# Two heads of a pair in separate partition halves, score matmuls on 64 rows of the array

## The chip, the core and the metric

The program runs on one core of a Trainium2 chip. A core has TensorE (PE, the 128x128 matmul array), VectorE (DVE), ScalarE (ACT), GpSimd (POOL) and SyncE (SP, which here only issues DMAs), each with its own instruction stream. They meet through semaphores. SBUF has 128 partitions; TensorE reads its two operands from SBUF, contracts over the partitions and writes to PSUM, which has 8 banks. The metric is the device time of one launch in microseconds (us).

## What is computed

A macaron stack of six blocks on x of 16 sequences, 256 positions, 128 features (float32). The parts the change touches are the score products of four attention stages, 16 heads of 8 features each:

```python
# L0_ffn (twice):   full attention
scores = einsum('bhqd,bhkd->bhqk', q, k) / sqrt(8);  attn = softmax(scores)
# L0_attn (once):   causal, with a linear position bias (slope per head)
scores = einsum('bhqd,bhkd->bhqk', q, k) * scale - slopes * rel, masked where k > q
# L1_attn (once):   a band of 64 keys around each query
```

Each is followed by the product with v, the division by the row sums, an output projection and a residual sum. Between them stand mixture-of-experts stages, which the change does not touch.

## The kernel before

`macaron` runs ten phases one after the other, with a barrier between them: full attention, experts, causal attention, full attention, experts, routing, experts, band attention, experts, final sum. The four attention phases are one function, `attention_phase` (L691), called with a `Kind`: "full" (phases 0 and 3), "causal" (phase 2), "band" (phase 7).

**Operands of the scores.** q and k are float32 and are cut into three bfloat16 parts each (`part`). The score of a head is a sum of six products of such parts, 6 x 8 = 48 rows of contraction (`PART_ROWS`, L49). Two heads make a pair; q of both heads lies in one tile, `c.q`, in rows 0 to 47 and 48 to 95. The k of head 0 of the pair has its 48 rows and zeros in the other head's rows, and the other way round (`c.k[:, r, par]`), so a matmul over 96 rows gives the score of one head. Rows 96 to 107 (`POS_ROW`) hold the position bias (zero but for causal), rows 108 and 109 (`MAX_ROW`) the negated row maxima of the two heads. These rows of `c.q` and `c.k` are loaded once a phase from `qpos` and `kpos` (L750 to L754), before SP's loop.

**Two passes.** `first` (L1019) computes the scores with queries on the partitions, one step for each of 16 (half of the queries, pair u): two matmuls, one for each head, into bank 4 or 5, and DVE takes the maximum over the keys (L1002). The maxima `m` are rounded, turned by PE (L1096), negated by ACT into `mT` (L831) and copied by SP into rows 108 and 109 of `c.q` (L761). `second` (L1038) computes the scores again with keys on the partitions, 110 rows of contraction, so that the maximum is already taken off; one unit for each of 8 pairs: four matmuls, two heads by two halves of the keys. ACT takes the exponential (L839), and `values` (L1058, L1071) multiplies with v in tiles of 128x32 of the array, four heads at a time.

**The loop.** Every engine runs `body(i, r)` for i = 0 to 20, a software pipeline over the 16 sequences with three buffers. In turn i PE does, in 16 steps s: `first` of sequence i-2 in each step; `second` in every even step, for the last three units of sequence i-4 and then the first five of sequence i-3; `values` in steps 3, 7, 11 and 15; and in between the other matmuls: after step 0 the q/k projection of sequence i-1 (L1113), in step 2 the turning of the maxima, in step 3 and 5 the routing (L526, L544), then the v projection (L1137), the turning of the outputs (L1157, L1164), the output projection (L1169), the routing counts (L607 to L611) and the turning of the next input (L1182).

**From the projection to the operands.** In turn i ACT copies q and k of sequence i-1 out of PSUM (L859) and takes the first part (L866); POOL makes the other two (L805 to L809); SP writes the parts to DRAM (L770), waits for that, and loads them back into `c.q` and `c.k` in twelve DMAs (L780, L784), six for each head of the pair: 24, 16 and 8 rows of q and of k. `first` of that sequence, in step 0 of turn i+1, waits for all twelve (`operands_in`). SP's order within a turn is: the copy of the maxima (sequence i-3), the write of the parts, the twelve loads (sequence i-1).

## Time and profile before

| | us |
|---|---|
| median of 3 runs | 3200.44 |
| lowest, highest run | 3185.12, 3201.99 |
| span of the profiled execution | 3246.0 |
| PE busy in it | 2263.9 (70%) |
| DVE busy | 1590.7 (49%) |
| ACT busy | 950.1 (29%) |
| POOL busy | 837.8 (26%) |

The full phases lie at about 20 to 490 us and 1070 to 1540 us of the span, the causal one at 620 to 1065, the band one at 2230 to 2790. Times in rows are from the span's start. An engine's busy share says nothing by itself: what a stage is worth is read from the wait that ends last in it. Matmuls are pipelined, so the records overlap: the pace of a stream is read from the distance between starts, not from the length of a record. A float32 matmul shows as two records. SPq is SP's queue of DMA issues; the time of a row there is that of the issue, not of the transfer.

### The profile page before, as it was taken

How to read it: one execution, taken by the hardware profiler on the slowest of the kernel's cores; microseconds unless marked ns; L12 is line 12 of the kernel's file. 1: busy time of each engine (PE TensorE's matmuls, PEld its weight loads, DVE VectorE, ACT ScalarE, POOL GpSimd, SP SyncE). 2: the span in 40 equal slices, each digit the busy share in tenths (PEclk: the TensorE clock that was granted, in tenths of full speed). 3: DMA queues.
4: the chain of work that ended last, by engine and by line, in shares of the span. 5: the costliest groups of instructions: out<-in, count | busy, mean ns of one | idle time of the engine just before them, and what ended most of it. 6: DMA issues, size and time to landing. Idle time of an engine off the chain costs nothing. (4 is left out here: it accounts for less than half of the span.)

```text
span 3246.0 us, 59606 instructions
## 1 busy us (share of the span) xinstructions
PE 2263.9 (70%) x17948; PEld 1564.3 (48%) x17949; DVE 1590.7 (49%) x4901; ACT 950.1 (29%) x1692; POOL 837.8 (26%) x1157
## 2 busy tenths in 40 slices
PE   2778777657788477777761199994677777699970
PEld 0444445445666244444541056663565566366650
DVE  3666653244454266664335354443465565444443
ACT  0444542223344144454220022221233323122210
POOL 3333320122220233332017500002334442100006
PEclk9888888878898588888885599997788888799995
DMA  4111101111111111110123211111122121111113
GB/s 139 48 53 55 53 24 43 45 56 52 51 58 36 36 53 52 53 51 25 45 58 94 66 43 39 38 39 50 60 66 63 62 63 42 39 38 39 39 43 91
DMA packets 191607, 170.45 MB, mean 53 GB/s; under 512 B 23944, under 2 KB 168736, under 8 KB 191160
## 3 DMA queue, kind: packets, MB, share of 16 engines
q1 hardware_dynamic: 174048, 139.20, 13.8%
q0 software_dynamic: 13056, 27.29, 2.9%
q10 hardware_dynamic: 4352, 2.10, 0.2%
q8 instruction: 77, 1.26, 0.2%
q14 instruction: 74, 0.61, 0.1%
HBM read 102.66 MB, written 65.27 MB: 52 GB/s over the span
## 5 line engine op out<-in xcount | busy, mean ns | idle before, releaser
L1002 DVE TENSOR_REDUCE m<-ps 128x2 f32<-128x512 f32 (+2 forms) x1024 | 603.3, 604 | 607.2 <-PE ps L1016 311.5
L839 ACT ACTIVATE prob<-ps 128x1024 f32<-128x1024 f32 (+2 forms) x512 | 455.1, 889 | 591.5 <-PE ps L1016 304.7
L1013 PE MATMUL ps<-k,q 96*128 96x256 bf16 (+2 forms) x2048 | 431.7, 293 | 275.5 <-DMA k<-parts 240.2
L1508 PE MATMUL ps<-w,xT 128*128 x980 | 489.3, 616 | 53.2 <-issue 47.6
L1391 DVE COPY hidT<-ps 128x512 f32<-128x512 f32 x284 | 196.3, 691 | 462.7 <-PE ps L1523 462.7
L1016 PE MATMUL ps<-mask,idb 128*128 128x128 bf16 (+1 forms) x2048 | 384.3, 252 | 8.2 <-issue 8.2
L1013 PEld LDWEIGHTS ps<-k,q 96*128 96x128 bf16 (+1 forms) x2048 | 216.2, 111 | 356.2 <-DMA k<-parts 161.3
L1013 PE MATMUL ps<-q,k 110*128 110x256 bf16 (+2 forms) x2048 | 375.6, 282 | 4.1 <-issue 2.2
L1533 PE MATMUL ps<-w,hidT 128*128 x2272 | 300.8, 275 | 2.6 <-DVE y L1398 2.3
L1071 PE MATMUL ps<-prob,v 128*32 128x256 f32 (+4 forms) x4608 | 279.3, 372 | 7.1 <-ACT oT L847 4.8
L1414 ACT ACTIVATE sg<-ps 128x512 f32<-128x512 f32 x206 | 123.0, 597 | 544.7 <-PE ps L1508 544.7
L1533 PEld LDWEIGHTS ps<-w,hidT 128*128 128x128 f32 x2272 | 276.1, 192 | 3.9 <-issue 3.9
L1508 PEld LDWEIGHTS ps<-w,xT 128*128 128x128 f32 x980 | 167.2, 194 | 172.7 <-issue 172.1
L1013 PEld LDWEIGHTS ps<-q,k 110*128 110x128 bf16 x2048 | 215.1, 109 | 66.8 <-issue 33.2
L1016 PEld LDWEIGHTS ps<-mask,idb 128*128 128x128 bf16 x2048 | 225.6, 110 | 19.1 <-issue 13.7
L675 POOL DMA_INDIRECT rows<-rows,s_idx x192 | 192.1, 1001 | 78.7 <-issue 46.3
L805 POOL TENSOR_TENSOR rest<-qk,part 128x512 f32<-128x512 f32 x64 | 74.3, 1160 | 517.8 <-ACT part L866 517.8
L1071 PEld LDWEIGHTS ps<-prob,v 128*32 128x32 f32 x4608 | 126.8, 121 | 106.8 <-issue 56.7
L338 POOL COPY y_idx<-posn 128x4 int32 (+1 forms) x48 | 8.8, 183 | 653.5 <-POOLq L279 640.9
L1523 PE MATMUL ps<-idf,hid 128*128 128x128 f32 x1136 | 172.2, 275 | 2.0 <-DVE hid L1402 2.0
L1523 PEld LDWEIGHTS ps<-idf,hid 128*128 128x128 f32 x1136 | 134.6, 142 | 68.8 <-issue 60.4
L1570 POOL DMA_INDIRECT A<-outs,posn x64 | 60.8, 951 | 389.8 <-PEq L1550 370.6
(178 smaller groups left out, 2884.9 us busy)
## 6 DMA issues: line engine op xcount, KB each, us to landing
parts<-part SPq DMA_DIRECT2D x128, 192.0 KB
x_in<-rows SPq DMA_DIRECT2D x284, 64.0 KB
outs<-y SPq DMA_DIRECT2D x284, 64.0 KB, 1.5
q<-parts SPq DMA_DIRECT2D x128, 96.0 KB
k<-parts SPq DMA_DIRECT2D x128, 96.0 KB
q<-parts SPq DMA_DIRECT2D x128, 64.0 KB
k<-parts SPq DMA_DIRECT2D x128, 64.0 KB
w<-in_w SPq DMA_DIRECT2D x16, 432.0 KB
```

Of the source, the lines that this page charges most:

```text
L675: nc.gpsimd.indirect_dma_start(out=c.rows[:, :], out_offset=bass.IndirectOffsetOnAxis(ap=self.idx[:, t, k:k + 1], axis=0), in_=self.rows[: ...
L805: split.step(nc.gpsimd.tensor_tensor(rest[:, 0, :, :], qk[:, :, :], part[:, 0, :, :], ALU.subtract))
L839: nc.scalar.activation(prob[:, unit % 4, :, 0:kind.width], second_ps[unit % 2][:, :, 0:kind.width], ACT.Exp, scale=SCALE).then_inc(exp_don ...
L1002: ins = nc.vector.reduce_max(m[:, qt, :, u], first_ps[s % 2][:, 0:2 * count].rearrange("p (h k) -> p h k", h=2), AX)
L1013: nc_ins = nc.tensor.matmul(out, lhsT, rhs, start=True, stop=mask is None)
L1016: nc_ins = nc.tensor.matmul(out[:, at[0]:at[1]], c.idb[:, :], cols_, start=False, stop=True)
L1071: ins = nc.tensor.matmul(pv_ps[32 * g:32 * g + 32, to:to + count], c.v[:, rb, kt, 4 * j + g, :], prob[:, (2 * j + g // 2) % 4, g % 2, at:a ...
L1391: nc.vector.tensor_copy(hidT[:, k % 2, :], hT_ps[k % 2]).then_inc(h_taken.sem, 1)
L1414: ins = nc.scalar.activation(sg[:, (k + 1) % 2, :], up_ps[(k + 1) % 2][0], ACT.Silu)
L1508: ins = nc.tensor.matmul(up_ps[(k + 1) % 2][w], xT[:, (k + 1) % 2, :], c.w[:, bass.ds(e * stride + w * FF, FF)], start=True, stop=bool(layer))
L1523: ins = nc.tensor.transpose(hT_ps[k % 2][:, f * P:(f + 1) * P], hid[:, k % 2, f * P:(f + 1) * P], c.idf[:, :])
L1533: ins = nc.tensor.matmul(y_ps[:, 0:D], hidT[:, (k - 1) % 2, f * P:(f + 1) * P], c.w[:, bass.ds(e * stride + (ups * FF + f * D), D)], start ...
```

## The change

The rows are laid out anew: head 0 of a pair has partitions 0 to 63, head 1 has 64 to 127. Each half holds 48 rows of parts, 6 of position bias and 2 for the maxima (`POS_ROW` 48, `MAX_ROW` 54, `SCORE_K` 56, each counted from the start of the half). For the full kind (`tiled`) a score matmul takes only its head's half: 48 rows in `first`, 56 in `second`, in one 64x128 tile of the array. The causal and band kinds still take both halves in one matmul, over 118 or 112 rows in `first` and 120 in `second`.

A step of `first` now does one head (h = s % 2) for two pairs (u, u + 1) and not two heads for one pair, so bank 4 only holds head 0 and bank 5 head 1; the write of the maxima follows. In `second` the loop over the halves of the keys is now outside, the loop over heads inside, so that consecutive matmuls alternate between the heads. The copy of `mT` becomes two DMAs, one for each head; the constants are loaded in twelve DMAs a phase in place of six.

```diff
--- before.py
+++ after.py
@@ -47,8 +47,9 @@
 W1_PIECE = (EXPERTS + 1) * W1 // SEQS
 B0 = FF + D
 PART_ROWS = 6 * HD
-POS_ROW = 2 * PART_ROWS
-MAX_ROW = POS_ROW + 12
+HALF = P // 2
+POS_ROW = PART_ROWS
+MAX_ROW = POS_ROW + 6
 SCORE_K = MAX_ROW + 2
 
 SHARED_BLOCKS = (0, TILES)
@@ -109,6 +110,7 @@
                      "causal": [(0, 0, 256, True), (1, 128, 128, False)],
                      "band": [(0, 0, 160, True), (1, 96, 64, False), (1, 160, 96, True)]}[name]
         self.score_k1 = MAX_ROW if self.causal else POS_ROW
+        self.tiled = self.full
 
         self.combine_at, self.normalise_at = (8, 14) if self.band else (4, 11)
 
@@ -727,7 +729,7 @@
         v_done, v_taken = ph.count("v_done", 1), ph.count("v_taken", 1)
         first_done, first_max = ph.count("first_done", 16), ph.count("first_max", 16)
         max_steps = ph.chain("max_steps", 3 if kind.band else 1)
-        mT_done, mT_taken, max_in = ph.count("mT_done", 1), ph.count("mT_taken", 1), ph.count("max_in", 16)
+        mT_done, mT_taken, max_in = ph.count("mT_done", 1), ph.count("mT_taken", 1), ph.count("max_in", 32)
         em_done = ph.count("em_done", 1)
         second_done, exp_done = ph.count("second_done", 8), ph.count("exp_done", 8)
         pv_done, pv_taken = ph.count("pv_done", 4), ph.count("pv_taken", 2)
@@ -747,10 +749,12 @@
 
             load = 0
             for r in range(DEEP):
-                for dst, src in ((c.q[POS_ROW:MAX_ROW, r, :, :], t["qpos"][int(kind.causal)]),
-                                 (c.k[POS_ROW:SCORE_K, r, :, :, :], t["kpos"][int(kind.causal)])):
-                    sp.dma_start(dst.bitcast(U16), src).then_inc(consts.sem, 16)
-                    load += 1
+                for par in range(2):
+                    at = HALF * par
+                    for dst, src in ((c.q[at + POS_ROW:at + MAX_ROW, r, :, :], t["qpos"][int(kind.causal), par]),
+                                     (c.k[at + POS_ROW:at + SCORE_K, r, :, :, :], t["kpos"][int(not kind.tiled) + int(kind.causal), par])):
+                        sp.dma_start(dst.bitcast(U16), src).then_inc(consts.sem, 16)
+                        load += 1
             sp.wait_ge(consts.sem, 16 * load)
 
             def body(i, r):
@@ -758,7 +762,9 @@
                 if live(b):
 
                     sp.wait_ge(mT_taken.sem, mT_taken.after(b))
-                    sp.dma_start(c.q[MAX_ROW:MAX_ROW + 2, rb, :, :], mT[:, :]).then_inc(max_in.sem, 16)
+                    for par in range(2):
+                        at = HALF * par + MAX_ROW if kind.tiled else HALF + MAX_ROW + par
+                        sp.dma_start(c.q[at:at + 1, rb, :, :], mT[par * PAIRS:(par + 1) * PAIRS, :]).then_inc(max_in.sem, 16)
                 b, rb = i - 1, (r - 1) % DEEP
                 if live(b):
 
@@ -773,7 +779,7 @@
                     if begun(b - DEEP):
                         sp.wait_ge(second_done.sem, second_done.after(b - DEEP))
                     for par in range(2):
-                        row = PART_ROWS * par
+                        row = HALF * par
                         for count in (3, 2, 1):
 
                             src = c.parts[rb, 0, 0:count, par]
@@ -992,15 +998,15 @@
                     b = i - 2
                     if live(b):
 
-                        qt, u = s // 8, s % 8
+                        qt, h, u = s // 8, s % 2, s % 8 // 2 * 2
                         count = keys(qt)[1]
                         dve.wait_ge(first_done.sem, first_done.after(b, s + 1))
                         if s == 0:
 
                             if begun(b - 1):
                                 dve.wait_ge(max_steps.sem, max_steps.after(b - 1))
-                        ins = nc.vector.reduce_max(m[:, qt, :, u],
-                                                   first_ps[s % 2][:, 0:2 * count].rearrange("p (h k) -> p h k", h=2), AX)
+                        ins = nc.vector.reduce_max(m[:, qt, h, u:u + 2],
+                                                   first_ps[h][:, 0:2 * count].rearrange("p (u k) -> p u k", u=2), AX)
                         ins.then_inc(first_max.sem, 1)
                     if s == 15 and rt and live(i - 4):
                         rt.moments(nc, dve, i - 4)
@@ -1016,23 +1022,27 @@
                     nc_ins = nc.tensor.matmul(out[:, at[0]:at[1]], c.idb[:, :], cols_, start=False, stop=True)
                 return nc_ins
 
+            def half(h, n):
+
+                return slice(HALF * h, HALF * h + n) if kind.tiled else slice(0, HALF + n)
+
             def first(b, rb, s):
 
-                qt, u = s // 8, s % 8
+                qt, h, u = s // 8, s % 2, s % 8 // 2 * 2
                 lo, count = keys(qt)
                 if s == 0:
                     pe.wait_ge(operands_in.sem, operands_in.after(b))
                 if not isinstance(b, int) or 16 * b + s > 1:
                     pe.wait_ge(first_max.sem, first_max.after(b, s - 1))
-                kr = kind.score_k1
-                for h in range(2):
+                rows = half(h, kind.score_k1)
+                for v in range(2):
                     mask = None
                     if kind.causal:
                         mask = ((count - P, count), c.mask[:, 0:P])
                     if kind.band:
                         mask = ((0, 160), c.mask[:, 2 * P + 160 * qt:2 * P + 160 * (qt + 1)])
-                    ins = score(first_ps[s % 2][:, h * count:(h + 1) * count], c.q[0:kr, rb, u, qt * P:(qt + 1) * P],
-                                c.k[0:kr, rb, h, u, lo:lo + count], mask)
+                    ins = score(first_ps[h][:, v * count:(v + 1) * count], c.q[rows, rb, u + v, qt * P:(qt + 1) * P],
+                                c.k[rows, rb, h, u + v, lo:lo + count], mask)
                 ins.then_inc(first_done.sem, 1)
 
             def second(b, rb, u):
@@ -1041,8 +1051,9 @@
                     pe.wait_ge(max_in.sem, max_in.after(b))
                 if not isinstance(b, int) or 8 * b + u > 1:
                     pe.wait_ge(exp_done.sem, exp_done.after(b, u - 1))
-                for h in range(2):
-                    for kt in range(2):
+                for kt in range(2):
+                    for h in range(2):
+                        rows = half(h, SCORE_K)
                         lo, count = kind.queries[kt]
                         mask = None
                         if kind.causal:
@@ -1051,8 +1062,8 @@
                             mask = ((0, 160), c.mask[:, 2 * P + 320 + 160 * kt:2 * P + 320 + 160 * (kt + 1)])
                         at = kind.at[kt]
                         ins = score(second_ps[u % 2][:, h, at:at + count],
-                                    c.k[0:SCORE_K, rb, h, u, kt * P:(kt + 1) * P],
-                                    c.q[0:SCORE_K, rb, u, lo:lo + count], mask)
+                                    c.k[rows, rb, h, u, kt * P:(kt + 1) * P],
+                                    c.q[rows, rb, u, lo:lo + count], mask)
                 ins.then_inc(second_done.sem, 1)
 
             def values(b, rb, j):
@@ -1700,16 +1711,17 @@
     first = 2.0 ** (-2.0 ** (-(math.log2(HEADS) - 3)))
     slopes = (np.array([first * first ** n for n in range(HEADS)]).astype(f32) / f32(SCALE)).astype(f32)
     pos = np.arange(SEQ)
-    qpos = np.zeros((2, 12, PAIRS, SEQ), f32)
-    kpos = np.zeros((2, 14, 2, PAIRS, SEQ), f32)
-    kpos[:, 12, 0], kpos[:, 13, 1] = 1.0, 1.0
+    qpos = np.zeros((2, 2, 6, PAIRS, SEQ), f32)
+    kpos = np.zeros((3, 2, 8, 2, PAIRS, SEQ), f32)
+    for par in range(2):
+        kpos[0, par, 6, par] = 1.0
+        kpos[1:, 1, 6 + par, par] = 1.0
     for par in range(2):
         s = slopes[par::2]
-        r = 6 * par
-        qpos[1, r:r + 3] = thirds(np.ascontiguousarray(np.broadcast_to(s[:, None], (PAIRS, SEQ))))
-        kpos[1, r:r + 3, par] = -pos.astype(f32)
-        qpos[1, r + 3:r + 6] = thirds(s[:, None] * pos[None, :].astype(f32))
-        kpos[1, r + 3:r + 6, par] = 1.0
+        qpos[1, par, 0:3] = thirds(np.ascontiguousarray(np.broadcast_to(s[:, None], (PAIRS, SEQ))))
+        kpos[2, par, 0:3, par] = -pos.astype(f32)
+        qpos[1, par, 3:6] = thirds(s[:, None] * pos[None, :].astype(f32))
+        kpos[2, par, 3:6, par] = 1.0
     out = {
         "x": i["L0_attn_x"].reshape(-1, D), "bc": bc, "col": col, "wqkv": wqkv, "wo": wo, "gw": gw, "w0": w0, "w1": w1,
         "b0": np.concatenate([i["L0_ffn_b1"], i["L0_ffn_b2"]], axis=1), "idf": ident, "idb": half(ident),
```

## Rows read from the trace of the kernel before

**Rows 1.** Who waited for whom, 100 to 450 us: total us, times, longest.

```profile
PE ps L1013 <- DMA k<-parts: 43.8, 14, 6.2
```

**Rows 2.** The same, 1130 to 1500 us.

```profile
PE ps L1013 <- DMA k<-parts: 53.7, 15, 10.1
```

**Rows 3.** Timeline of PE, one turn: start, length, line, operation, count, idle time before.

```profile
306.29 0.60 PE L1013 MATMUL ps<-k,q 96*128 96x256 bf16 x2 [3.17 <-DMA k<-parts]
306.69 1.91 PE L1113 MATMUL ps<-nT,wqkv 128*128 128x256 f32 x4
308.39 0.64 PE L1013 MATMUL ps<-k,q 96*128 96x256 bf16 x2
...
316.11 0.60 PE L1013 MATMUL ps<-q,k 110*128 110x256 bf16 x4
...
328.88 0.60 PE L1013 MATMUL ps<-q,k 110*128 110x256 bf16 x4
331.73 0.39 PE L1013 MATMUL ps<-k,q 96*128 96x256 bf16 x2 [2.25 <-DMA k<-parts]
```

**Rows 4.** Timeline of ACT, POOL and SP in that turn.

```profile
308.80 0.84 ACT L859 ACTIVATE qk<-ps,col 128x256 f32<-128x256 f32 x2 [4.12 <-PE ps L1113]
...
310.47 1.15 POOL L805 TENSOR_TENSOR rest<-qk,part 128x512 f32<-128x512 f32 x1 [5.66 <-ACT part L866]
...
312.92 1.16 POOL L809 TENSOR_TENSOR part<-rest,part 128x512 bf16<-128x512 f32 x1 [0.18 <-POOL part L806]
...
310.67 0.65 SPq L761 DMA_DIRECT2D q<-mT  x1
314.18 0.92 SPq L770 DMA_DIRECT2D parts<-part  x2
317.02 0.73 SPq L780 DMA_DIRECT2D q<-parts  x1
```

**Rows 5.** DMA queues, 324.5 to 331 us: packets, MB, share of 16 engines.

```profile
q1 hardware_dynamic: 128, 0.40, 15.8%
```

**Rows 6.** Timeline of PE, first and last landing in phase 0.

```profile
57.07 0.61 PE L1013 MATMUL ps<-k,q 96*128 96x256 bf16 x2 [14.51 <-DMA k<-parts]
...
429.87 0.61 PE L1013 MATMUL ps<-k,q 96*128 96x256 bf16 x4 [2.07 <-DMA k<-parts]
```

**Rows 7.** Who waited for whom, 700 to 1020 us (causal phase).

```profile
PE ps L1013 <- DMA k<-parts: 46.3, 12, 7.0
```

**Rows 8.** Timeline of PE around value matmuls, at full and at half clock.

```profile
321.10 0.60 PE L1013 MATMUL ps<-q,k 110*128 110x256 bf16 x4
321.54 0.60 PE L1013 MATMUL ps<-k,q 96*128 96x256 bf16 x4
322.07 1.07 PE L1071 MATMUL ps<-prob,v 128*32 128x256 f32 x16
323.08 0.66 PE L1157 MATMUL ps<-idf,oT 128*128 128x128 f32 x4
...
310.08 1.03 PE L1013 MATMUL ps<-q,k 110*128 110x256 bf16 x4
310.91 1.06 PE L1013 MATMUL ps<-k,q 96*128 96x256 bf16 x4
311.90 1.94 PE L1071 MATMUL ps<-prob,v 128*32 128x256 f32 x16
```

**Rows 9.** Windows: us, PE, PEld, DVE, ACT, POOL busy, clock, DMA share, GB/s.

```profile
306.30:309.00 2.70, 2.70 (x8) 1.64 (x8) 1.28 (x4) 0.20 (x1) 0.00 (x0) 0.50 0.00 0
```

**Rows 10.** L1113: min/median/max ns in phase 0; then busy us, mean, 100 to 410.

```profile
L1113 PE MATMUL ps<-nT,wqkv x60: 378/634/636, 57.5 to 407.3; 128*128 128x256 f32 x60
...
L1113 PE MATMUL ps<-nT,wqkv 128*128 128x256 f32 x52 | 20.5, 537 | 0.0
```

**Rows 11.** Constant loads of all phases: issue ns min/median/max.

```profile
L752 SPq DMA_DIRECT2D q<-in_qpos x12: 312/360/399, 23.3 to 2231.3; - x12
```

**Rows 12.** Who waited for whom on SP, 30 to 60 us.

```profile
SPq L770 <- DMA k<-in_kpos: 2.6, 1, 2.6
```

## The prediction

> **What bounds the kernel now.** The change touches the four attention phases, and only the two full ones (phases 0 and 3) change the shape of their matmuls, so I first read who waits for whom in the steady part of each full phase. TensorE (PE) waits there for the loaded operands of the next sequence, 14 times in 350 us of phase 0 [rows 1] and 15 times in 370 us of phase 3 [rows 2]: once in every turn of the loop. Then I read one turn in order of time. PE finishes the previous turn with four score matmuls at 328.88 (done at 329.48) and stands still until 331.73, when the operands land [rows 3]. So PE has 2.25 us to spare in this turn; the mean wait is 43.8 / 14 = 3.1 us [rows 1].
>
> What makes the operands late is a loop through the DMA, not PE's load. One turn, from landing to landing, 306.29 to 331.73, is 25.44 us, and its pieces follow one another without a gap over 0.2 us [rows 3, 4]: the first score matmuls and the q/k projection L1113 on PE, 306.29 to 308.60, 2.31 us; the ScalarE (ACT) copies up to 310.47; the three-way split on GpSimd (POOL) to 314.08, 3.6 us; the two writes to DRAM, issued at 314.18, until the first load is issued at 317.02, 2.84 us; the twelve loads from 317.02 to 331.73, 14.71 us. PE holds 2.31 of 25.44 us of this loop. The loads' last 6.5 us run at 15.8% of sixteen engines [rows 5], two and a half engines' worth: their pace is their own. Over phase 0 the landings at 57.07 and 429.87 [rows 6] are 15 turns apart, 24.85 us each. The causal phase has the same wait, 12 times in 320 us [rows 7].
>
> **The change part by part**, against the profiled execution's 3246.0 us. That is 1.4% above the median of the runs shown, 3200.44, so I scale at the end by 0.986. There are 15 turns in each full phase in which first(0) is followed by L1113: 30 turns.
>
> Concurrent pairs. `second` now alternates the halves, so two of its four matmuls may run at once. Four take 0.44 us at the full clock (321.10 to 321.54) and 0.83 us at half (310.08 to 310.91) [rows 8]. Halved, a unit gives 0.22 or 0.42 us; with some three of a turn's eight units in the slow stretch at its start, that is about 3 x 0.42 + 5 x 0.22 = 2.4 us of PE time per turn. `first` puts both matmuls of a step in one half, so they stay in line. All of this lies ahead of the 2.25 to 3.1 us wait for the loads: worth nothing on the path while the loads are late. What is late next, if the cover went, is PE itself.
>
> Changes of array shape. No row shows a 64-row tile. The nearest rows are the value matmuls L1071, which use 128x32 tiles. Four score matmuls take 0.44 us when more of their kind follow and 0.53 us when L1071 follows: 0.09 us to enter. Sixteen L1071 take 1.01 us to the next instruction, while L1113 streams its 2 x 256 float32 columns in 1.70 us at half clock (306.69 to 308.39 [rows 3]), 0.85 us at full, and eight value sums of 256 columns, four at a time, are as many: an estimate of 0.16 us at most to leave. At half clock entering costs 0.99 - 0.83 = 0.16 us [rows 8]. I take 0.12 us fast and 0.16 us slow for each change of shape; the bounds are 0 and 0.25 us (entry and exit of a value group together). Counting PE's order by the code, a turn has 10 changes now (four value groups, one transpose of the maxima) and 27 after, since every full-array instruction between two score groups makes two. The 17 new ones cost 17 x 0.12 to 0.16 = 2.0 to 2.7 us of PE time per turn, which cancels the pairs' 2.4. PE's spare time stays about where it is. The Trainium skill, TensorEngine Tiling (Array Packing), section Tiling Modes, says that a change of mode, not only of tile, drains the engine; it speaks against this change, and the 0.09 to 0.16 us above agree with it for 128x32 tiles, but no row here shows it for 64 rows.
>
> One of the new changes is on the loop: first(0) to L1113, after a wait, mostly at the low level (the granted clock is 0.50 there [rows 9]; half clock is 1.2, full 2.4 GHz). So 30 x 0.16 = **+4.8 us**; bounds 0 and 30 x 0.25 = 7.5. A gain is excluded: both matmuls of first(0) are in one half and run one after the other as before.
>
> Clock on the loop. L1113's records last 378 to 636 ns with a median of 634, and 537 ns in the mean [rows 10]: most turns run it at half clock, some faster. Four records a turn: all at half clock would cost 4 x 0.097 x 30 = +12 us, all at full clock would give 4 x 0.158 x 30 = -19 us. It hangs on how long PE idles before the landing, and by the sums above that stays: I take 0 and keep both ends.
>
> Copy of the maxima, q from mT. One DMA becomes two, in all four attention phases; the issue takes 0.65 us on SP (310.67 [rows 4]). Behind it on SP stands the write of the parts at 314.18, so 2.86 us are free there. The PE work that waits for it (second, unit 0) starts at 316.11 [rows 3], 4.8 us after the present issue ends. ACT's next mT waits for it a turn later. Taken as 0; without that cover, in the last turns where no load is waited for, 0.65 us once per phase: bounds 0 and +2.6.
>
> Constants. Six loads become twelve at each attention phase's start, of about 0.36 us each on SP [rows 11]: 2.2 us more. In phase 0 alone something waits for them: the write of the first parts, 2.6 us [rows 12]. They stand behind the load of the first experts' weights on the same queue (`load_phase`), so their end may not move at all: bounds 0 and +2.2, I take **+1.2**. In the other phases the trace has no such wait.
>
> Tails. After the last landing of a full phase nothing is waited for from DRAM, and 19 units of `second` run. Gain at most 2 x 19 x 0.22 = 8.4 us if shape changes were free, loss at most 2 x 19/8 x 17 x 0.12 = 9.7 us if pairs did not overlap: I take 0, bounds -8 and +10.
>
> Nothing else. The operand loads keep their number, bytes and sources; only the second head's rows move from 48 to 64. The maximum over `first` reads as many columns and writes two neighbours instead of two strided words. The causal and band phases keep number, columns and array shape of their matmuls (full array, 118 to 120 rows instead of 108 to 110); only their order changes.
>
> Sum: 4.8 + 1.2 = +6 us, 3252 in the profiled execution, times 0.986: **3206 us**.
>
> **The rivals.**
> Slower, by shape changes: if one costs more than (2.25 + 2.4) / 17 = 0.27 us, PE uses up its spare time and replaces the loads as the bound in every steady turn of the full phases. At 0.4 us: 17 x 0.4 - 2.4 - 2.25 = 2.15 us a turn, and 0.4 on the loop: 30 x 2.55 = 77 us, 3282. Against it: the dearest entry and exit of a value group together is 0.25 us [rows 8].
> Slower, by the clock: PE starts each turn at 0.50 [rows 9] and runs fast from about 316 us on (four score matmuls at 316.11 take 0.60 us, as at 321.10 [rows 3, 8]). If half-used rows or the gaps at shape changes make the clock rise later, each us of delay costs 0.5 us of PE time; from a delay of 4.5 us on, the spare 2.25 us are gone. A delay of 8 us costs 1.75 x 30 = 52 us: 3257. For it: the rise takes some 10 us even now. Against it: PE has as much to do as before.
> Faster, PE was the bound: then the pairs' 2.4 us a turn would come off, 30 x 2.4 = 72 us, 3135. Against it: the wait in every turn [rows 1, 2]. The Trainium skill, TensorE: Matmul & The Clock Gate, Part 3, gives nearly full overlap for row tiles; that is the most this rival could use.
> Faster, by the clock on the loop: all L1113 fast, -19 us, 3187.
> Not what it says: the halves run in line. Then PE loses the 2.4 us and keeps the 2.0 to 2.7 of shape changes; the wait for the loads shrinks to 0 to 1 us and the time hardly moves, 3206 to 3216. It counts with the forecast.
>
> **How the numbers follow.** Chances: forecast (with the halves in line) 0.70; slower by shape changes 0.08; slower by the clock 0.10; PE the bound 0.05; faster loop clock 0.07. Low ends together give -27 us, high ends +34 us, and they will not all meet; 3180 to 3232 holds the forecast, the faster loop clock and the mildest slow cases, and leaves out some 0.2. A measurement tells about 0.5%, 16 us, from no change: faster (under 3184) 0.05 + half of 0.07 + 0.03 = 0.12; slower (over 3216) most of 0.18 and some of the forecast's upper end = 0.19; same 0.69.
>
> **What would show it.** Right: the wait for the operands stays in every turn of both full phases, at 2 to 4 us; the turn stays within 0.3 us of 24.85; the second matmul of each pair in `second` starts almost with the first, and the gap before L1113 grows by 0.1 to 0.2 us. Wrong: no such wait is left (PE is the bound), the loads take another time than 14.7 us because the second head's rows moved, or the clock stays at 0.50 past the middle of a turn.

## The result, and the profile after

| | before | after |
|---|---|---|
| median, us | 3197.76 | 3222.16 |
| ratio to before, 95% interval | | 1.0086, 1.0060 to 1.0113 |
| span of the profiled execution | 3246.0 | 3228.7 |
| PE busy in it | 2263.9 | 2249.2 |

The changed kernel is slower, by 24 us in the medians; the ratio of the runs is 1.0086, which is 27 us, and its interval is clear of 1. The time lies in the range (3180 to 3232), but on the other side of the 0.5% bound: "within 0.5%" was forecast as likeliest, with a sum of +6 us.

The two spans must not be compared. The profiled execution of before has an unusually long band phase, 562 us against 516 to 525 us in every other execution below that does not move the projection; that alone is some 40 us, and the stretch after it is another 7 us longer. So the stages are compared one by one. Lengths of the four attention phases, from the first instruction of each to the first of the next phase in the trace, one execution each:

| us | full (0) | causal | full (3) | band |
|---|---|---|---|---|
| before | 472.4 | 449.2 | 473.6 | 561.9 |
| after | 485.0 | 457.4 | 486.2 | 518.7 |

Each full phase is 12.6 us longer, the causal one 8 us. The stretches between the attention phases agree within 1 us. These are single executions, and the profiled one of after was the slowest of its four runs (3230.38 us): in three other executions whose full phases are on the full array (e7, e8, e9 below) these last 469 to 472 and 465 us, and the causal phase lasts 444 us in e4, which leaves it as it was.

First, who waited for whom on PE, after, 100 to 450, 1130 to 1500 and 700 to 1020 us (total us, times, longest):

```profile
PE ps L1019 <- DMA k<-parts: 44.9, 13, 5.8
...
PE ps L1019 <- DMA k<-parts: 56.1, 14, 9.2
...
PE ps L1019 <- DMA k<-parts: 52.5, 12, 6.8
```

These answer to [rows 1, 2, 7]. The wait for the operands is still there in nearly every turn: 44.9 / 13 = 3.5 us and 56.1 / 14 = 4.0 us, against 43.8 / 14 = 3.1 and 53.7 / 15 = 3.6 us. The loads still set the turn. So what was lost in these turns must lie on the loop through the DMA, and not in PE's load. One turn of after, PE, from landing to landing (start, length, line, operation, count, idle time before):

```profile
338.17 0.60 PE L1019 MATMUL ps<-k,q 48*128 48x256 bf16 x2 [4.62 <-DMA k<-parts]
338.70 2.08 PE L1124 MATMUL ps<-nT,wqkv 128*128 128x256 f32 x4
340.71 0.60 PE L1019 MATMUL ps<-k,q 48*128 48x256 bf16 x2
...
342.27 0.61 PE L1019 MATMUL ps<-q,k 56*128 56x256 bf16 x4
342.67 0.64 PE L1019 MATMUL ps<-k,q 48*128 48x256 bf16 x4
343.24 1.93 PE L1082 MATMUL ps<-prob,v 128*32 128x256 f32 x16
...
353.33 0.39 PE L1019 MATMUL ps<-q,k 56*128 56x256 bf16 x4
353.56 0.39 PE L1019 MATMUL ps<-k,q 48*128 48x256 bf16 x4
353.87 1.07 PE L1082 MATMUL ps<-prob,v 128*32 128x256 f32 x16
...
363.93 0.39 PE L1019 MATMUL ps<-k,q 48*128 48x256 bf16 x2 [2.46 <-DMA k<-parts]
```

And ACT, POOL and SP's queue of issues in that turn:

```profile
340.99 0.84 ACT L865 ACTIVATE qk<-ps,col 128x256 f32<-128x256 f32 x2 [5.81 <-PE ps L1124]
...
342.67 1.16 POOL L811 TENSOR_TENSOR rest<-qk,part 128x512 f32<-128x512 f32 x1 [8.84 <-ACT part L872]
...
342.86 1.41 SPq L767 DMA_DIRECT2D q<-mT  x2
346.39 0.93 SPq L776 DMA_DIRECT2D parts<-part  x2
349.26 0.76 SPq L786 DMA_DIRECT2D q<-parts  x1
```

Beside [rows 3, 4] the loop can be read piece by piece. Landing to the start of ACT's copies: 340.99 - 338.17 = 2.82 us, before 308.80 - 306.29 = 2.51 us. ACT to POOL 1.68 us (before 1.67), POOL to the write 3.72 (3.71), write to the first load 2.87 (2.84), first load to the next landing 14.67 (14.71). Only the first piece grew, by 0.31 us, and it is the only one that PE works in. It starts with first(0) and L1124, and the projection starts 0.53 us after first(0) where it was 0.40.

The pairs do overlap. Four matmuls of a unit of `second` take 0.40 us at half clock (342.27 to 342.67) and 0.23 us at full (353.33 to 353.56), against 0.83 and 0.44 [rows 8].

The granted clock, by windows over both steady stretches, before and then after (columns as in [rows 9]):

```profile
100.00:450.00 350.00, 272.73 (x2265) 166.13 (x2266) 227.09 (x668) 168.38 (x232) 121.95 (x197) 0.85 0.15 50
1130.00:1500.00 370.00, 291.08 (x2350) 176.43 (x2350) 239.35 (x694) 175.72 (x241) 128.28 (x208) 0.83 0.15 50
```

```profile
100.00:450.00 350.00, 275.34 (x2218) 133.37 (x2220) 223.37 (x657) 165.13 (x228) 121.76 (x197) 0.79 0.15 51
1130.00:1500.00 370.00, 278.71 (x2186) 134.06 (x2185) 232.94 (x669) 162.80 (x226) 130.94 (x214) 0.75 0.15 51
```

Of the two levels (1.2 and 2.4 GHz), a mean of 0.85 and 0.83 puts 30 and 34% of the time at the low one; at 0.79 and 0.75 it is 42 and 50%.

### The profile page after: what moved, and what is told of

Same layout as the page of the kernel before. It is cut to its first block and busy times, and to the rows that moved or that the text cites. A ratio compares the mean times of both kernels' runs of the same rounds, so it can differ in the third digit from the quotient of the medians.

```text
span 3228.7 us, 59672 instructions
## 1 busy us (share of the span) xinstructions
PE 2249.2 (70%) x17926; PEld 1471.4 (46%) x17949; DVE 1597.7 (49%) x4901; ACT 949.1 (29%) x1692; POOL 836.9 (26%) x1157
## 5 line engine op out<-in xcount | busy, mean ns | idle before, releaser
L1019 PE MATMUL ps<-k,q 48*128 48x256 bf16 (+2 forms) x2048 | 405.6, 302 | 329.1 <-DMA k<-parts 298.0
L1019 PEld LDWEIGHTS ps<-k,q 48*128 48x128 bf16 (+2 forms) x2048 | 183.1, 110 | 424.6 <-DMA k<-parts 193.1
L1022 PE MATMUL ps<-mask,idb 128*128 128x128 bf16 (+1 forms) x2048 | 369.7, 246 | 0.0
L1019 PE MATMUL ps<-q,k 56*128 56x256 bf16 (+3 forms) x2048 | 313.7, 291 | 6.1 <-DMA q<-mT 5.9
L1082 PE MATMUL ps<-prob,v 128*32 128x256 f32 (+4 forms) x4608 | 300.5, 393 | 7.7 <-ACT oT L853 5.8
L1019 PEld LDWEIGHTS ps<-q,k 120*128 120x128 bf16 (+1 forms) x2048 | 141.3, 103 | 90.3 <-issue 64.9
```

Source lines behind the costliest of these rows:

```text
L1019: nc_ins = nc.tensor.matmul(out, lhsT, rhs, start=True, stop=mask is None)
L1022: nc_ins = nc.tensor.matmul(out[:, at[0]:at[1]], c.idb[:, :], cols_, start=False, stop=True)
L1082: ins = nc.tensor.matmul(pv_ps[32 * g:32 * g + 32, to:to + count], c.v[:, rb, kt, 4 * j + g, :], prob[:, (2 * j + g // 2) % 4, g % 2, at:a ...
```

## The experiments

**Theory**: the loop through the DMA still bounds, and its PE piece grew, by the change of shape between first(0) and the projection and by the low clock at the landing. **Rivals**: the cost is not the tile but what came along (constants, copies, order, rows); or PE has become the bound, and pairs or their lack decide.

**e1, the new layout on the full array.**

```diff
-        self.tiled = self.full
+        self.tiled = False
```

> The changed kernel with the new rows, the new order of first and second and all the new DMAs, but score matmuls over both halves (the whole array) in the full kind too. Theory A (the loss is the 64-row tile itself: a shape change between first(0) and the projection on the loop, and PE's clock rising later in each turn, which slows the projection): the full phases go back to those of before, 484 and 486 us to some 473, the stretch from landing to projection from 0.48 to 0.33 us, and the time to 3198 to 3206 (the rest is the constants in phase 0 and whatever the causal phase lost). Theory B (the loss is what comes beside the tile: twelve constant loads, two copies of the maxima, rows at 64, new order): stays at 3222.

Measured: 3212.25 us, ratio 1.0035 (1.0022 to 1.0048). So of 1.0086 some 0.0051, 16 us, is the tile, and 0.0035, 11 us, came along with it. By the intervals the tile's part is 7 to 26 us; e2 below, which has the tile too, lies 0.0055 above e1. In the full phases its clock is as before (0.85 and 0.84), and so is the start of a turn.

**e2, the loop over heads outside again in `second`**, after otherwise.

```diff
-                for kt in range(2):
-                    for h in range(2):
+                for h in range(2):
+                    for kt in range(2):
```

> The changed kernel with the loops of second turned back (heads outside), so that two matmuls in a row mostly use the same half. Theory A (the loads are the bound in the full phases, PE's savings lie under the wait): PE needs up to 2 us more a turn, the wait for the operands shrinks to 1 to 2 us, and the time stays at 3222 within 8 us; it may even fall a little, if a shorter wait keeps the clock up for the projection. Rival C (PE is the bound): 2.4 us x 30 turns more, 3290.

Measured: 3230.39 us, 1.0090 (1.0070 to 1.0110), no different from after. But it did not take the pairs away. Timeline of PE, e2, at half and then at full clock:

```profile
345.36 0.61 PE L1019 MATMUL ps<-q,k 56*128 56x256 bf16 x4
345.76 0.64 PE L1019 MATMUL ps<-k,q 48*128 48x256 bf16 x4
346.33 1.93 PE L1082 MATMUL ps<-prob,v 128*32 128x256 f32 x16
...
361.49 0.42 PE L1019 MATMUL ps<-q,k 56*128 56x256 bf16 x4
361.74 0.38 PE L1019 MATMUL ps<-k,q 48*128 48x256 bf16 x2
...
363.95 0.40 PE L1019 MATMUL ps<-q,k 56*128 56x256 bf16 x4
364.18 0.38 PE L1019 MATMUL ps<-k,q 48*128 48x256 bf16 x2
```

A unit takes 0.23 to 0.25 us at full clock here too, where two matmuls of one head follow each other in the program. At half clock the eight matmuls of a unit and two steps, in the program's order head 0, 0, 1, 1, 0, 0, 1, 1, take 0.97 us to the next group, as in after (342.27 to 343.24). In line they would take 8 x 0.21 us (0.83 / 4 [rows 8]); with only neighbours of different heads side by side, five times 0.21 us, 1.04 us. So two matmuls of one head in a row do not hold up the other head's. How that comes about is not shown, as the trace does not name the head of a record. So e2 says nothing on what the pairs are worth; it says that the order of heads does not matter.

**e3 and e4, the clock at the landing.** Ahead of PE's wait for the operands, in each steady turn of the full phases, eight matmuls of 512 columns whose result is thrown away; nothing of the computation is left out. e3 on after, e4 on before.

```diff
+                    if s == 0 and kind.full and live(i - 2) and begun(i - 3):
+                        pe.wait_ge(first_max.sem, first_max.after(i - 2, -1))
+                        for _ in range(8):
+                            nc.tensor.matmul(first_ps[0][:, 0:512], c.idb[:, :], c.mask[:, 0:512], start=True, stop=True)
```

> The changed kernel with eight more full-array bfloat16 matmuls of 512 columns (on constants, their result is thrown away) in each turn of the full phases, between the last score group of a turn and the wait for the operands; 1.7 us at full clock, 3.4 at half. Theory A (low clock on the loop): the wait is filled, the projection runs at full clock in nearly every turn (from start to the ACT copy 1.33 in place of 2.0 us on average), a turn is shorter by 0.6 to 0.8 us, 30 turns, 3222 - 20 = 3202, unless the added matmuls delay the scores. Rival B: the loop does not feel PE's clock, 3222 or, where the added matmuls outlast the wait, slower.

> The kernel before with the same eight added matmuls. Theory A: projection from 1.81 and 1.85 to 1.33 us on average and first(0) at full clock, so 0.5 to 0.6 us a turn less, 30 turns, 3198 - 16 = 3182, clearly faster than before. Rival B: 3198. It also gives a second execution of the untouched causal and band phases.

Measured: e3 3209.27 us, 1.0042 (1.0022 to 1.0063); e4 3184.98 us, 0.9944 (0.9924 to 0.9964). More work on PE makes both faster, by 13 and 15 us in the medians (before was 3200.19 in these runs): PE's work there is free, and a higher clock is the likely gain. It is the case of the Trainium skill, TensorE: Matmul & The Clock Gate, Part 1, HAM oscillation: a loop that waits for a DMA in every turn loses its clock in every turn. The traces here agree in part: without added work 12 to 24 of 28 landings are at half clock (the table below), not all. Where in the kernel the gain lies is not shown: e4's full phases, 470 and 464 us in its one trace, are no shorter than those of e7 to e9 (469 to 472 and 465 us). The gain is the same for both kernels, and the difference between them is still 24 us. So the clock at the landing alone does not explain the change's cost. The waits of e3 and of e4, 100 to 450 us:

```profile
PE ps L1019 <- DMA k<-parts: 30.7, 10, 5.5
```

```profile
PE ps L1013 <- DMA k<-parts: 31.0, 14, 5.8
```

e4 still waits in all 14 turns; in e3 some four turns have no wait left, PE itself is late there. e4's granted clock in the two stretches is 0.91 and 0.91, e3's 0.85 and 0.83 with the same added work: in the kernel with the halves the clock stays low for longer in the rest of the turn.

**e11, the change of shape on the loop.** After, but the first step of a full phase's turn takes head 1 and runs over 112 rows of the full array (the other head's rows are zero in k). The number of changes of shape stays; this one now lies ahead of the landing.

```diff
-                rows = half(h, kind.score_k1)
+                rows = half(h, kind.score_k1) if s or not kind.full else slice(0, HALF + PART_ROWS)
```

(and `h = (s + 1) % 2` in `first` and in the maximum.)

> The changed kernel; in the full phases the first step of first takes head 1 (then head 0, and so on), and this one step runs over 112 rows of the full array, so that the step and the projection behind it have one shape. The number of changes of shape in a turn is the same; the one that lay behind the landing of the operands now lies ahead of it, inside PE's wait. If that change is on the loop at its 0.15 us, the distance from the start of the step to the projection falls from 0.48 to about 0.33 us, the turn by as much, and the time by 30 x 0.15 = 4.5 us, to a ratio near 1.007. If the change of shape there costs nothing and the distance grew by the clock alone, it stays at 0.43 us or more and the time does not move. If pairs and clock are the whole loss, the ratio stays at 1.0086.

Measured: 3220.22 us, 1.0074 (1.0051 to 1.0098). Timeline of PE and ACT, e11, a landing at half clock:

```profile
379.95 0.60 PE L1019 MATMUL ps<-k,q 112*128 112x256 bf16 x2 [5.73 <-DMA k<-parts]
380.35 1.91 PE L1124 MATMUL ps<-nT,wqkv 128*128 128x256 f32 x4
...
382.46 0.84 ACT L865 ACTIVATE qk<-ps,col 128x256 f32<-128x256 f32 x2 [6.55 <-PE ps L1124]
```

Landing to ACT's copies is 2.51 us again, as before the change [rows 3, 4]; the projection starts after 0.40 us and its four records take 1.91 us together, not 2.08. So in the trace the change of shape costs 2.82 - 2.51 = 0.31 us at half clock in this piece, 0.13 ahead of the projection and the rest within it. In the time the gain is 2 us, with intervals that hold 0 as well as the 30 x 0.3 = 9 us that this price asks for. Its one trace shows more: the two full phases last 473 and 480 us against 485 and 486 in after, 19 us less together. But the two profiled executions are 11 us apart where the medians are 2 apart, and the causal and band phases of e11 are 8 us longer together than those of after. The price is shown on the loop; its share of the time is not.

**e7, e8, e9: what came along, on before.** e7 loads the constants in twelve DMAs, e8 copies the maxima in two, e9 takes the new order of `first`, of the maxima and of `second`.

```diff
-                for dst, src in ((c.q[POS_ROW:MAX_ROW, r, :, :], t["qpos"][int(kind.causal)]),
+                for par in range(2):
+                    for dst, src in ((c.q[POS_ROW + 6 * par:POS_ROW + 6 * par + 6, r, :, :],
...
-                    sp.dma_start(c.q[MAX_ROW:MAX_ROW + 2, rb, :, :], mT[:, :]).then_inc(max_in.sem, 16)
+                    for par in range(2):
+                        at = MAX_ROW + par
+                        sp.dma_start(c.q[at:at + 1, rb, :, :], mT[par * PAIRS:(par + 1) * PAIRS, :]).then_inc(max_in.sem, 16)
...
-                qt, u = s // 8, s % 8
+                qt, h, u = s // 8, s % 2, s % 8 // 2 * 2
```

> The kernel before with its six constant loads a phase cut into twelve (6 rows of q, 7 of k each), nothing else. Theory D (half of the loss that stays with the whole array, 11 us of e1_full_array, is the constants: narrower loads hold the DMA engines longer at the start of a phase): first turn of phase 0 +1.5 us, from the constants to the first projection +1.3 us in the causal phase and +2.9 in the band phase, in all +6 us, 3206. Rival E (they are hidden, the loss is the copies or the order): 3200.

> The kernel before with the copy of the maxima cut into two DMAs, one row each, nothing else. Theory D (the other half is these copies, where second waits for them, at the end of the phases): the waits of the score matmuls on q from mT grow from some 4 to some 13 us over the run, the stretch after the last projection of the causal phase from 66 to some 70 us, in all +4 to +6 us, 3205. Rival E: 3200, as SP has room for the second issue in every turn.

> The kernel before, its rows and its full array kept, with only the order of the change: a step of first does one head for two pairs and not two heads for one pair, and the maximum is written accordingly, second has its loop over heads inside; in all four attention phases. It asks where the remaining 1.0035 of the change without its tile comes from. If the order costs (the maxima of a pair are complete one step later than before), the ratio is about 1.002 to 1.003 and the causal and band phases grow by some 3 us each. If the order is free and the rest belongs to the rows (118 to 120 of them, the second head's parts at partition 64) or to the constants, it is 1.000 within 0.0015.

Measured: e7 3198.21 us, 1.0012 (0.9998 to 1.0025); e8 3196.80 us, 1.0001 (0.9990 to 1.0013); e9 3191.96 us, 0.9992 (0.9976 to 1.0008). Copies and order show no cost, within 4 us. The constants may cost some 4 us. Together that is some 2 of the 11 us by the middle values; all of it would need the upper ends of the intervals. What differs further in e1 (118 to 120 rows in the causal and band phases, the second head's rows at partition 64 for the loads) was not tried alone: up to some 9 us stay open.

**e5 and e6: the loop itself.** The projection of sequence i-1 is put ahead of first(0) of sequence i-2 in PE's order, so that it no longer waits for the landing; SP waits for the previous loads ahead of issuing the next. e6 on before, e5 on after.

```diff
+                    if begun(b - 1):
+                        sp.wait_ge(operands_in.sem, operands_in.after(b - 1))
...
-                    if live(i - 2):
-                        first(i - 2, (r - 2) % DEEP, s)
...
+                    if live(i - 2):
+                        first(i - 2, (r - 2) % DEEP, s)
```

(the second pair of lines stands behind the matmuls of the step; `values` moves with it.)

> The kernel before with the projection L1113 in front of first(0) in PE's order, so that it no longer waits for the operands of the sequence ahead (the loads of one sequence then wait for the landing of the one ahead, as they did in fact before). Theory A (the loop through the DMA sets the turn, PE only by what it holds of it): the projection leaves the loop, the loads start when the parts are written or second of the oldest sequence is done, some 1 to 1.6 us earlier in a turn; PE's own work of 22.5 us then is close to the bound. 1 to 1.5 us x 15 turns x 3 phases: 3135 to 3155. Rival C (PE is the bound): 3200.

> The changed kernel with the same move. Theory A: the same gain or more, since first(0) and the projection with a change of shape between them were on its loop (0.49 + 2.0 us against 0.33 + 1.8): 3222 - 1 to 1.9 us x 30 turns - 15 to 20 in the causal phase, 3145 to 3175. If PE is then the bound in the full phases, the pairs show for the first time: the kernel with halves would be no slower than e6_before_early. If shape changes and the clock eat the pairs, it stays slower by 10 us or more.

Measured: e6 3047.24 us, 0.9534 (0.9519 to 0.9548), faster than both kernels; e5 3068.50 us, 0.9584 (0.9567 to 0.9601). The gain is two to three times what I had expected. The move is made in all four attention phases: by the lengths in the traces some 60 us of the 148 lie in the two full ones, as many in the causal one and 25 to 30 in the band. Who waited for whom on PE, e6 and then e5, 100 to 430 us:

```profile
PE ps L1015 <- DMA k<-parts: 17.9, 6, 3.2
PE ps L1159 <- ACT oT L849: 12.1, 15, 1.6
PE ps L1015 <- DVE m L1004: 8.6, 14, 1.6
```

```profile
PE ps L1021 <- DVE m L1010: 15.1, 22, 2.0
PE ps L1021 <- DMA k<-parts: 14.9, 8, 6.7
```

The loads end a wait in 6 and 8 turns only, about every second one. Two such landings in a row, PE, e6 and then e5:

```profile
234.42 0.61 PE L1015 MATMUL ps<-k,q 96*128 96x256 bf16 x4 [2.70 <-DMA k<-parts]
...
281.82 1.03 PE L1015 MATMUL ps<-k,q 96*128 96x256 bf16 x4 [3.00 <-DMA k<-parts]
```

```profile
194.89 0.61 PE L1021 MATMUL ps<-k,q 48*128 48x256 bf16 x4 [1.19 <-DMA k<-parts]
...
242.78 0.61 PE L1021 MATMUL ps<-k,q 48*128 48x256 bf16 x4 [1.22 <-DMA k<-parts]
```

Two turns together last 47.40 us in e6 and 47.89 in e5. Without the wait that ends them PE needs 44.40 and 46.67 us, so in this piece the halves cost PE itself (47.89 - 1.22 - 47.40 + 3.00) / 2 = 1.1 us a turn, with a granted clock of 0.89 in e6 and 0.79 in e5 over 100 to 430 us. A mean turn of the two full phases, from projection to projection, is 23.42 us in e6 and 24.26 us in e5. So the halves do not gain where the loads set only every second turn; neither of the two runs has PE as the bound throughout.

**e10, e6 with the added matmuls of e4.**

> The kernel before with the projection ahead of the first step, as before, and with eight matmuls of 512 columns whose result is thrown away ahead of PE's wait for the operands in each steady turn of the full phases. PE waits there for the loads only 6 times in 330 us now (17.9 us) and is the bound otherwise. If PE is the bound, the added work (8 x 0.21 us fast, 1.7 us a turn) goes on top: up to 28 x 1.7 = 48 us, against what a higher clock gives back; a ratio to the kernel before of 0.955 to 0.968. If the clock is worth more than the matmuls cost, it is under 0.950.

Measured: 3049.08 us, 0.9533 (0.9505 to 0.9560), as e6. PE waits for no landing from 100 to 430 us now, so the added matmuls are PE's own time. The clock rises (0.94 and 0.91 over 100 to 450 and 1130 to 1500 us) and gives back what they cost and no more. The best version is e6.

**The turns of the full phases, put together.** Means over the 14 inner turns of each full phase, from the starts of the named instructions; a landing counts as one at half clock where the four records of the projection take over 1.6 us together:

| | turn, us | landing to ACT's copies, us | landings at half clock, of 28 |
|---|---|---|---|
| before | 25.09 | 2.17 | 19 |
| e1 (new layout, full array) | 24.91 | 2.05 | 15 |
| e7 (twelve constant loads) | 24.79 | 2.04 | 17 |
| e8 (two copies) | 24.69 | 1.93 | 12 |
| e9 (order) | 24.77 | 2.05 | 17 |
| after | 25.58 | 2.54 | 24 |
| e2 | 25.57 | 2.50 | 22 |
| e11 (first step whole) | 25.05 | 2.10 | 18 |
| e3 (after, added matmuls) | 25.22 | 2.01 | 10 |
| e4 (before, added matmuls) | 24.75 | 1.84 | 12 |

One execution each. Kernels that should be alike in these turns differ: on the full array without added work (before, e1, e7, e8, e9) the turn is 24.69 to 25.09 us, the piece 1.93 to 2.17 and the count 12 to 19. After and e2 lie clearly above all of them; e4 and e11 do not lie clearly outside.

## Why the prediction was right or wrong

**What bounds: right.** The wait for the operands stays in nearly every turn, at 3.5 and 4.0 us, and four of the five pieces of the loop are within 0.1 us of [rows 3, 4]. e6 shows it by the time: one reordering that takes the PE piece off the loop is worth 148 us on before. The time came out in the range, but not by the sum: +6 was forecast and +24 measured, and the terms for the change of shape, the clock and the constants were all too low. The margin kept for mild slow cases held it. Of the signs named, the wait of 2 to 4 us, the unchanged loads and the gap ahead of the projection (0.13 us longer) came true; the turn did not stay within 0.3 us of 24.85 (25.58 in the mean), and the clock rose only about the middle of the turn (half clock at 343.24, full at 353.33 in the turn above).

**Concurrent pairs: overlap right, size wrong.** They overlap, and they are worth nothing on the path, as forecast. But "`first` puts both matmuls of a step in one half, so they stay in line" failed: two steps in a row, one for each head, overlap with each other and with `second`. Two steps ahead of a value group take 0.57 us at half clock (342.67 to 343.24) and 0.31 at full (353.56 to 353.87), against 0.99 and 0.53 [rows 8]. With the forecast's three slow and five fast units that is at most 3 x (0.43 + 0.42) + 5 x (0.21 + 0.22) = 4.7 us a turn, not 2.4. In the turn above only four units (three slow, one fast) have two steps right behind them, which makes it some 3.8 us.

**Changes of shape cancel the pairs: right in sum.** PE's work in a turn, the turn less the wait, in phase 0 (its turns are 24.95 us before and 25.44 after in the mean): 24.95 - 3.13 = 21.8 us before, 25.44 - 3.45 = 22.0 us after (waits for other engines included). So all of the 3.8 to 4.7 us is eaten. A part is the clock: 12% more of a turn at the low level is 3 us, 1.5 us of work. What is left, some 2.5 to 3.4 us over 17 changes, is 0.15 to 0.2 us each, an estimate; I had 0.12 to 0.16.

**The change of shape on the loop, +4.8 us: right in kind, too small.** 0.16 us, with a bound of 0.25, was taken; it measured 0.31 in the turn above. Over the turns that lie at one level all through it, the piece lasts 2.65 or 2.82 us at half clock in after and 2.35 or 2.51 in before and e11 (0.3 us in each), and at full clock 1.49 or 1.65 in after and e2 against 1.30 or 1.45 in before (0.2 us). 24 x 0.3 + 4 x 0.2 = 8.0 us over 28 turns, 8.6 over 30. I had read it off the entry to a value group [rows 8], which shows the entry alone; here the projection's own records grow as well (2.08 against 1.91). The Trainium skill, TensorEngine Tiling (Array Packing), Tiling Modes, says that a change of mode drains the engine: 64-row tiles show it now, at 0.2 to 0.3 us.

**The clock on the loop, taken as 0: too low.** The argument was that PE's idle time stays as it is, and it nearly does. What failed is that the clock then rises later: 24 landings at half clock in place of 19, and one costs 2.35 - 1.30 = 1.05 us more than one at full clock, +5 us within the bound of +12. That is suggestive only, since executions differ by seven such landings without a cause. The lower mean clock is firmer: 0.79 and 0.75 in after and the same or less in e2 (0.79 and 0.73) and e11 (0.78 and 0.72), against 0.83 to 0.85 in before, e1, e7, e8 and e9. But e11 has that low clock and turns of 25.05 us: in this trace a low clock in the rest of the turn, beside the loop, costs nothing that can be seen.

The two terms make 0.37 us a turn in the table (2.54 - 2.17), 11 us over 30 turns, of the tile's 16; against the mean of the five executions on the full array (2.05) they make 0.49 us, 15 us.

**Tails, taken as 0 with bounds of -8 and +10: not refuted.** Counted as the forecast did, from the last landing of a phase (to the first instruction of the next), they are 67.5 and 67.7 us long in after against 65.8 and 65.6: +3.8 us. But e2 has 64.6 and 63.3 with the same tiles, and e7 and e8, on the full array, have 62.7 to 63.5. Counted from the last projection, one turn earlier, they are 93.0 and 94.5 us against 89.0 and 89.1, but 89.8 and 88.8 in e2, and 90.2 and 93.5 in e11, with the same tiles. So the term is somewhere between 0 and 9 and not clear of the spread.

**Copy of the maxima, 0: right**, within e8's 4 us. The two issues take 1.41 us on SP and end at 344.27, 2.1 us ahead of the write.

**Constants, +1.2 with bounds 0 and +2.2: too narrow.** "In the other phases the trace has no such wait" failed. In the causal phase the first constant load, POOL's last gather of the first input rows, DVE's sum that takes them and the first projection, before (SP's queue, POOL, DVE and PE):

```profile
624.38 0.40 SPq L752 DMA_DIRECT2D q<-in_qpos  x1
...
626.50 0.96 POOL L343 DMA_INDIRECT y_in<-outs,y_idx  x1 [0.31 <-issue]
...
631.72 0.42 DVE L361 SCALAR_TENSOR_TENSOR X<-y_in,X 128x256 f32<-128x256 f32 x1 [9.94 <-DMA y_in<-outs,y_idx]
...
635.92 2.07 PE L1113 MATMUL ps<-nT,wqkv 128*128 128x256 f32 x4 [0.47 <-ACT nT L884]
```

and after:

```profile
636.72 0.36 SPq L756 DMA_DIRECT2D q<-in_qpos  x1
...
638.84 0.95 POOL L345 DMA_INDIRECT y_in<-outs,y_idx  x1 [0.30 <-issue]
...
640.52 0.30 SPq L756 DMA_DIRECT2D k<-in_kpos  x1
...
645.52 0.43 DVE L363 SCALAR_TENSOR_TENSOR X<-y_in,X 128x256 f32<-128x256 f32 x1 [11.40 <-DMA y_in<-outs,y_idx]
...
649.74 2.07 PE L1124 MATMUL ps<-nT,wqkv 128*128 128x256 f32 x4 [0.47 <-ACT nT L890]
```

11.54 us became 13.02. In the band phase it is 13.7 and 16.7 us, in phase 0 the first landing moves from 57.07 [rows 6] to 58.76. That is 1.5 + 3.0 + 1.7 = 6 us; with twelve loads alone (e7) the two starts move by 0.6 and 1.7 us. (e7 keeps the bytes, 336 KB of k constants a phase; the change loads 384 KB.) No instruction is seen to wait for the constants there, but DVE waits for the gathered rows: from POOL's last issue to DVE's sum it is 5.22 us before and 6.68 after, and from there to the projection 4.20 and 4.22. So the whole delay lies in the landing of the gather, which is under way while the constants are loaded. That the constants hold it up is the likely reading; e7's trace agrees (5.77 us), and no run separates it further.

**"Nothing else": wrong, or not settled.** The causal phase is 449.2 us before and 457.4 after, 454.5 in e1, but 457.3 in e7 and 454.3 in e9, which change little in it, and 444 in e4, which changes nothing in it. Some or all of the 8 us is the spread of single executions; see e1.

**The rivals.** Shape changes did not use up PE's spare time, and no 77 us came. The clock rose later, as that rival said, but PE's spare time stayed; the price was paid in the PE piece of the loop, by estimate 5 us and not 52. "PE was the bound" is out: the wait stayed in nearly every turn, and where the loads set only every second turn (e5, e6), the halves still lose. The halves do not run in line: a unit takes half its former time. Beyond the sum's +6, the measured +24 can be put together, by estimate, of: the change of shape on the loop, 4 more than taken; the clock there, about 5; and some 9 in tails, constants and what else came along, which the runs do not divide further. What the time shows is only that the tile as a whole costs some 16 us and what came along some 11.

## What to carry to other kernels

When a loop through a DMA sets the turn, price only what an edit does between the landing and the next issue: a gain beside the loop is worth nothing, and a small loss on it counts in every turn. First take off the loop what need not be there; here moving one projection ahead of the wait, in all four phases, was worth 148 us. Where another array shape is put in every few matmuls, as here, the changes of shape and a lower clock can take back what pairs on row tiles gain (e5 against e6: 21 us slower).

## What the runs showed of the hardware

- A change between a 64-row tile and the full array cost 0.3 us at half clock and 0.2 us at full in a chain that waits for the second shape.
- Matmuls in the two halves overlapped whichever way two heads were ordered in the program: four of 256 columns in 0.23 to 0.25 us at full clock.
- With the same added matmuls the granted clock of the full phases was 0.91 with full-array tiles (e4) and 0.83 to 0.85 with 64-row tiles (e3).
- Added work on a waiting TensorE made the kernel faster, by 13 to 15 us (e3, e4); where it no longer waited for the loads (e10), the time stayed as it was.
- A gather started beside twelve small loads in place of six landed 0.5 us (e7) to 1.5 us (after) later; why it was more in after was not tried.
